# Softmax sums inverted once, on 64 columns, their inverses spread through DRAM

## The chip, the cores and the metric

The kernel runs on one core of a Trainium2 chip. Its time is the device time in microseconds of one execution; a version is judged by the median of several runs. A core has TensorE (PE in the profile), VectorE (DVE), ScalarE (ACT), GpSimd (POOL) and SyncE (SP). Here SP issues most of the transfers, POOL some, and ACT none.

## The reference, cut to what matters

The program is a transformer block on x of shape (16, 512, 128): attention with 16 heads of 8 columns and relative positions, then a mixture of 16 experts with one expert per token and a shared expert. What the change touches is the softmax's division:

```python
scores = (content + relative) / jnp.sqrt(jnp.float32(hd))
w = jax.nn.softmax(scores, axis=-1)
out = jnp.einsum('bhqk,bhkd->bhqd', w, v) + jnp.einsum('bhqk,qkd->bhqd', w, rpv)
out = out.transpose(0, 2, 1, 3).reshape(B, S, D)
return out @ Wo.T + bo
```

The kernel computes exponentials without dividing, multiplies them with the values, and sums each row's exponentials as a ninth column of the values. So for each head and query there are 8 rows of output and one sum; each of the 8 rows must be divided by the sum, before the projection with Wo.

## The kernel before, in words

Attention works on pairs of batch rows: turn i of 8 (`turns`, line 312) handles pair i in 128 slots, and each engine runs through the slots in its own written order (the functions `turn`). Slot number = 32 x query tile + 8 x key tile + 4 x batch row of the pair + part. In a slot PE makes one bank of scores (`scores`, L835 to L844), ACT takes its exponential (`exponentials`, L1113), and PE makes one bank of raw products for the next pair (`natural`, L818 and L820), of which DVE takes the row maxima (`row_max`, L1369). Scores go round two PSUM banks: the scores of a slot wait for the exponential two slots earlier (L829). The products, and the small jobs of preparing and finishing, share two other banks named mix, so PE waits for DVE's reading of the one used two jobs ago (`wait_for_bank`, L344). The products with the values (`values`, L863 and L870) come a key tile later, in groups of two or four slots.

SP stores the outputs of a query tile and their sums to DRAM, as opv_d (`store_o`, L552) and orl_d (L559), from copies that ACT makes (L1118) and DVE (L1383). A half is 256 queries of both batch rows of a pair, 512 columns, with 128 partitions = 16 heads x 8 rows. `load_o` (L561) brings a half back: oA and oB, the two parts of the output; oS, the sum of each head, read 8 times from DRAM so that each of the head's 8 partitions has it; and xr, the residual. Four transfers for each of two batch rows, all on semaphore o_ld.

`finish` on DVE (L1386) then goes through numbered steps: step 0 waits for o_ld and adds oB to oA (L1392); steps 1 to 4 take the reciprocal of oS, 128 columns each (L1395); step 5 multiplies oA by oS (L1400) and tells PE by O_rdy; PE's `finish`, step 0, projects with Wo into a mix bank (L880); step 6 and later are bias, layer norm, the router and the places of tokens. The slots of these steps are written out. Half 0 counts from slot 85 of its own turn, half 1 from slot 24 of the next turn (`FINISH`, L1955), and the tables `finish_at` (L1546) and `FINISH_PE` (L1949) add to that: before, step 0 of half 0 stands in slot 94, the reciprocals in 95 to 98, the product in 99, PE's projection in 100; of half 1 step 0 in slot 33, the reciprocals in 40 to 43, the product in 46, the projection in 49. `LOAD_O` (L1956) puts SP's loads in slots 79 and 16.

In the last turn there is no next pair, so no products for row maxima and no row maxima. SP then also loads the experts' weights (L585, L587). Half 1 of the last pair is finished after the turns, among the work of the shared expert (L1596).

Of the kernel before, what the change touches and what calls it, by code (L numbers as in the profile page):

```python
# [33 lines left out]
F32 = mybir.dt.float32  # L34
# [7 lines left out]
B, S, D = 16, 512, 128  # L42
H, HD = 16, 8
M = 128
NP = B // 2
# [36 lines left out]
def attention(nc, out, x, Wq, bq, Wk, bk, Wv, bv, Wo, bo, rel_k, rel_v, w_router, gate_up, down, w_gate, w_up, w_down):  # L82
    ctx = ExitStack()
    outer = ExitStack()

    def dram(name, shape, dt):
        return nc.dram_tensor(name, shape, dt, kind="Internal").ap()


    qt_d = dram("qt_d", [B * H, ROWS_HEAD, S], F16)  # L90
    qm_d = dram("qm_d", [B * H, HD, NU, len(TERMS), S], F16)
    qn_d = dram("qn_d", [B * P, NE8 * NT * 16], F16)
    kt_d = dram("kt_d", [B * H, ROWS_TERM, NT, 2, P], F16)
    vs_d = dram("vs_d", [B, P, NT, 2 * H * 9], F32)
    rvp_d = dram("rvp_d", [512, HD], F32)
    opv_d = dram("opv_d", [B * H, HD + 1, S], F32)
    orl_d = dram("orl_d", [B * H * HD, S], F32)
    xs_d = dram("xs_d", [SORTED * P, ROW], F32)
    ysh_d = dram("ysh_d", [SORTED * P, D], F32)
    x2T_d = dram("x2T_d", [UNITS, P, S], F32)  # L100

    with outer:
        def osb(name, shape, dt):
            return outer.enter_context(nc.sbuf_tensor(name, shape, dt))

        ident = osb("ident", [P, P], F32)
        sgu = osb("sgu", [P, 2 * F], F32)
        sdn = osb("sdn", [P, 2, D], F32)
        ones = osb("ones", [P, P], F32)
        iota_e = osb("iota_e", [P, E], F32)  # L110
        owner = osb("owner", [P, E], F32)
        WE = osb("WE", [P, E, 2 * F + 2 * D], F32)
        c15 = osb("c15", [P, NT], F32)

        moe_sem = {n: outer.enter_context(nc.semaphore(n)) for n in MOE_SEMS.split()}
        with ctx:
            attention_phase(nc, ctx, locals())
# [22 lines left out]
def attention_phase(nc, ctx, a):  # L140
    (x, Wq, bq, Wk, bk, Wv, bv, Wo, bo, rel_k, rel_v, w_router, w_gate, w_up, w_down) = (
        a[n] for n in "x Wq bq Wk bk Wv bv Wo bo rel_k rel_v w_router w_gate w_up w_down".split())
    (qt_d, qm_d, qn_d, kt_d, vs_d, rvp_d, opv_d, orl_d, xs_d, ysh_d, x2T_d) = (
        a[n] for n in "qt_d qm_d qn_d kt_d vs_d rvp_d opv_d orl_d xs_d ysh_d x2T_d".split())
    ident, sgu, sdn, ones, iota_e, owner, WE, c15 = (a[n] for n in "ident sgu sdn ones iota_e owner WE c15".split())
    gate_up, down, out, we_ld, scat = a["gate_up"], a["down"], a["out"], a["moe_sem"]["we_ld"], a["moe_sem"]["scat"]

    def sb(name, shape, dt=F32):
        return ctx.enter_context(nc.sbuf_tensor(name, shape, dt))
# [7 lines left out]
    def part_of_shared(start, *shape):  # L157
# [58 lines left out]
    ms = sb("ms", [P, 2, NT * 16], F16)  # L216

    oA, oB, oS = (sb(n, [P, S]) for n in ("oA", "oB", "oS"))
    xr = sb("xr", [P, NT, D])
    y = sb("y", [P, NT, D])  # L220
    st2 = sb("st2", [P, NT, 6])
# [71 lines left out]
             "x_ld0 x_ld1 xn_step xn_done xT_ps xnT_rdy q_ps q_ev k_ps k_read k_ev v_ps v_ev qsplit ksplit "  # L293
             "qs_st qn_st qm_step qm_rdy qm_st ks_st vs_st qb_done qn_ld0 qn_ld1 nat_ps mx_done ms_step ms_done ms_st "
             "qc_ld0 qc_ld1 kc_ld0 kc_ld1 kc_ld2 kc_ld3 s_done exp_done pv_done pv_ev rel_ev o_st "
             "o_ld o_step O_rdy op_ps ln_step x1_done xn2_done x2T_ps x2T_ev lg_ps lg_read lg_ev "
             "dve_passed pool_passed sp_passed root root2 top_step sg_done number_step sg_step xs_done oh_rdy cnt_ps cnt_read al_step spot_rdy z_st "
             "x2T_st unit_ld0 unit_ld1 unit_ld2 unit_ld3 unit_gu unit_silu unit_hid unit_dn unit_out unit_st0 unit_st1 unit_st2 unit_st3")
    s = {n: sem(n) for n in names.split()}
# [102 lines left out]
    def _(sp):  # L402
# [158 lines left out]
        def load_o(n, half):  # L561

            c = 2 * n + half
            sp.wait_ge(s["o_st"], O_STORES * (NT * n + 2 * half + 2))
            sp.sem_inc(s["sp_passed"], 1)
            at_least(sp, "op_ps", c)
            at_least(sp, "x1_done", c)
            sp.sem_inc(s["sp_passed"], 1)
            q = slice(S // 2 * half, S // 2 * (half + 1))
            for b2 in range(2):  # L570
                cols = slice(S // 2 * b2, S // 2 * (b2 + 1))
                rows = opv_d[bass.ds((2 * n + b2) * H, H)]
                sp.dma_start(oA[:, cols], rows[:, 0:HD, q]).then_inc(s["o_ld"], 16)
                sp.dma_start(oB[:, cols], orl_d[bass.ds((2 * n + b2) * P, P), q]).then_inc(s["o_ld"], 16)
                sp.dma_start(oS[:, cols], rows[:, HD:HD + 1, q].broadcast_to([H, HD, S // 2])).then_inc(s["o_ld"], 16)
                sp.dma_start(xr[:, 2 * b2:2 * b2 + 2, :], x[bass.ds(2 * n + b2, 1), q, :].rearrange("o (t p) d -> p (o t) d", p=P)).then_inc(s["o_ld"], 16)

        def load_experts():
# [463 lines left out]
    def _(act):  # L1042
# [72 lines left out]
        def outputs(n, t, b2):  # L1115
            act.wait_ge(s["pv_done"], SLOTS * n + 32 * (t + 1) - (0 if b2 else 4))
            at_least(act, "o_st", O_STORES * (NT * n + t))
            nc.scalar.copy(pv_s[:, b2].rearrange("p h q -> p (h q)"), pv[b2][:]).then_inc(s["pv_ev"], 1)  # L1118

        def finish(n, b2, step, mix):  # L1120
            c = 2 * n + b2
            if step == 0:
                act.wait_ge(s["x2T_ps"], c + 1)
                at_least(act, "lg_ps", c)
                at_least(act, "x2T_st", 16 * c)
                nc.scalar.copy(x2T[:], mix[:]).then_inc(s["x2T_ev"], 1)
            else:
                act.wait_ge(s["lg_ev"], c + 1)
                nc.scalar.activation(sg[:], lmax[:], ACT.Exp, scale=-1.0).then_inc(s["sg_done"], 1)
# [4 lines left out]
        def turn(i, prev, nxt, nxt2):  # L1134
            for slot in range(SLOTS):
# [7 lines left out]
                for half in range(2):  # L1143
                    if (nxt2 if half else nxt) and slot - 64 * half in prep_at:
                        step = prep_at[slot - 64 * half]
                        prep(i + 1 + half, 1 - half, step, bank("prepare", half, min(step, 2)))

                due = (slot,)
                if slots_together(slot, nxt) == 4:
                    due = range(slot - 3, slot + 1) if slot % 4 == 3 else ()  # L1150
# [88 lines left out]
    def _(dve):  # L1239
# [146 lines left out]
        def finish(n, half, step, mix):  # L1386
            c = 2 * n + half
            base = 12 * c
            if step == 0:
                dve.wait_ge(s["o_ld"], 128 * (c + 1))  # L1390
                plain = oA[:].rearrange("p (a n u) -> p a n u", n=P // NU, u=NU)
                nc.vector.tensor_tensor(plain, plain, oB[:].rearrange("p (a u n) -> p a n u", n=P // NU, u=NU), ALU.add).then_inc(s["o_step"], 1)  # L1392
            elif step < 5:
                cols = slice(P * (step - 1), P * step)
                ins = nc.vector.reciprocal(oS[:, cols], oS[:, cols])  # L1395
                if step == 4:
                    ins.then_inc(s["o_step"], 1)
            elif step == 5:
                dve.wait_ge(s["o_step"], 2 * c + 2)
                nc.vector.tensor_tensor(oA[:], oA[:], oS[:], ALU.mult).then_inc(s["O_rdy"], 1)  # L1400
            elif step == 6:
                dve.wait_ge(s["op_ps"], c + 1)
# [55 lines left out]
        def place_tokens(n, half, part, mix):  # L1458
# [83 lines left out]
            elif part == 27:  # L1542
                link(27, vec.tensor_tensor(owner[:], owner[:], below[0][:], ALU.subtract))

        prep_at = ({1: 0, 2: 1, 7: 2, 21: 3}, {-19: 0, -18: 1, -12: 2, 21: 3})
        finish_at = ({9: 0, 10: 1, 11: 2, 12: 3, 13: 4, 14: 5, 15: 6, 17: 7, 20: 8, 27: 9, 28: 10, 31: 11, 32: 12, 36: 13, 39: 14, 40: 15, 41: 16},  # L1546
                     {9: 0, 16: 1, 17: 2, 18: 3, 19: 4, 22: 5, 25: 6, 26: 7, 27: 8, 30: 9, 34: 10, 35: 11, 36: 12, 41: 13, 46: 14, 49: 15, 50: 16})
        place_at = ([(41, 0)] + [(42 + part, part) for part in range(1, PLACE_STEPS + 1)],
                    [(54, 0)] + [(54 + part // 2, part) for part in range(1, PLACE_STEPS + 1)])

# [403 lines left out]
OUTPUTS_AT = (5, 8)  # L1954
FINISH = (85, 24)  # L1955
LOAD_O = (79, 16)  # L1956
SCATTER_AT = (34, 98)
SCATTER_STEP = (4, 2)

# [42 lines left out]
```

## Time and profile before

| | |
|---|---|
| median of 3 runs | 1718.09 us (1711.2 to 1721.44) |
| the profiled execution | 1712.45 us, its span 1710.7 us |
| mean granted TensorE clock | 0.979 |
| busy share of the span | PE 91%, PEld 71%, DVE 73%, ACT 65%, POOL 31% |
| reciprocals of oS (L1395) | 64, 936 ns each (median) |

The profile is of one execution. Engines' busy times overlap, so a share says how much of the span an engine worked and not what the time hangs on; the chain of waits follows back from the last instruction what each step waited for. In a timeline a row is one instruction, or some of the same kind in a row (x4), with its start, its length and, in brackets, how long its engine had been idle and what ended that.

### The profile page before, as it was taken

To read this page: it belongs to the slowest core of one execution; us is meant where nothing else is said; L and a number is where in the kernel's file an instruction comes from. 1 tells how busy PE (TensorE), PEld (TensorE's weight loads), DVE (VectorE), ACT (ScalarE), POOL (GpSimd) and SP (SyncE) were. 2 spreads that over 40 slices of the span, in tenths; PEclk is the share of its full clock that TensorE was granted. 3 is DMA by queue.
4 is the path that set the end of the run, shared out by engine and by line. 5 is a ranking of instruction groups with operands and counts; after the bars stand their busy time and mean duration, and the time that the engine had idled before them with its cause. 6 is when DMAs were issued, how large, how long until landed. Compare 5 with 4: busy or idle time off the path is not lost.

```text
span 1710.7 us, 68389 instructions
## 1 busy us (share of the span) xinstructions
PE 1550.9 (91%) x28642; PEld 1208.3 (71%) x28642; DVE 1242.3 (73%) x3520; ACT 1116.2 (65%) x2053; POOL 530.1 (31%) x1090
## 2 busy tenths in 40 slices
PE   5889899999999999999999999999999989888882
PEld 2347777777777777777777877777777766558872
DVE  7996568787878787877787788877874344625875
ACT  4447667776777677767776777677756764337771
POOL 5522021323131313131314142313110213561556
PEclk8999999999999999999999999999999999999996
DMA  3478855765563456354635563546335734224551
GB/s 87 137 195 229 156 166 97 199 140 163 94 174 60 137 101 170 57 150 93 165 58 150 104 160 51 152 102 154 46 68 104 224 73 112 84 88 112 162 148 37
DMA packets 489140, 212.13 MB, mean 124 GB/s; under 512 B 330663, under 2 KB 462436, under 8 KB 488832
## 3 DMA queue, kind: packets, MB, share of 16 engines
q1 hardware_dynamic: 474112, 165.74, 43.4%
q0 software_dynamic: 14720, 42.03, 7.0%
q8 instruction: 225, 3.69, 0.9%
q14 instruction: 83, 0.68, 0.1%
HBM read 105.73 MB, written 102.85 MB: 122 GB/s over the span
## 4 chain that ended last, share of the span: by engine, by line
PE 65%; DVE 20%; SPq 6%; issue 5%; DMA 1%; ACT 1%; another core or an unknown queue 1%; ACTq 0%; POOL 0%; DVEq 0%; POOLq 0%
PE pv L863 11%; PE mix L818 11%; DVE mx L1369 10%; PE sc L838 7%; PE sc L844 7%; PE rel L870 6%; PE mix L820 6%; PE sc L1018 4%; PE sc L835 3%; DVE oS L1395 1%; SPq L559 1%; PE rel L971 1%; PE sc L961 1%; PE pv L962 1%; PE mix L880 1%
## 5 line engine op out<-in xcount | busy, mean ns | idle before, releaser
L1113 ACT ACTIVATE w<-sc,escale 128x512 f32<-128x512 f32 x1024 | 687.2, 688 | 363.4 <-PE sc L844 201.4
L1369 DVE TENSOR_REDUCE mx<-mix 128x1 f32<-128x512 f32 x960 | 643.0, 683 | 225.1 <-PE mix L820 212.7
L818 PE MATMUL mix<-WE 128*32 128x512 f16 (+1 forms) x1968 | 401.5, 400 | 35.7 <-DVE mx L1369 25.4
L863 PE MATMUL pv<-w,shared_part 128*9 128x128 f32 x8192 | 373.3, 274 | 3.2 <-issue 3.1
L820 PE MATMUL mix<-Wn,WE 128*32 128x384 f16 (+3 forms) x1968 | 296.7, 305 | 2.5 <-issue 2.5
L870 PE MATMUL rel<-w,shared_part 128*32 128x128 f32 x5120 | 259.2, 273 | 1.9 <-issue 1.9
L844 PE MATMUL sc<-shared_part,Wt 96*128 96x64 f16 x5120 | 258.3, 192 | 1.3 <-issue 1.3
L863 PEld LDWEIGHTS pv<-w,shared_part 128*9 128x9 f32 x8192 | 205.4, 91 | 75.8 <-issue 47.5
L838 PE MATMUL sc<-shared_part 104*128 104x128 f16 x2560 | 250.2, 219 | 3.4 <-DVE mx L1369 1.8
L838 PEld LDWEIGHTS sc<-shared_part 104*128 104x128 f16 x2560 | 180.0, 98 | 83.6 <-issue 31.5
L1098 ACT ACTIVATE WE<-qp,hmask 128x256 f16<-128x256 f16 x500 | 215.6, 498 | 23.5 <-PE sc L820 23.5
L844 PEld LDWEIGHTS sc<-shared_part,Wt 96*128 96x128 f16 x5120 | 212.7, 97 | 1.4 <-issue 1.4
L818 PEld LDWEIGHTS mix<-WE 128*32 128x32 f16 (+1 forms) x1968 | 144.1, 141 | 88.8 <-DVE mx L1369 68.9
L820 PEld LDWEIGHTS mix<-Wn,WE 128*32 128x32 f16 (+1 forms) x1968 | 160.7, 151 | 19.1 <-issue 4.1
L835 PE MATMUL sc<-shared_part 104*32 104x512 f16 x1536 | 156.5, 386 | 3.8 <-ACT w L1113 1.8
L870 PEld LDWEIGHTS rel<-w,shared_part 128*32 128x32 f32 x5120 | 154.9, 110 | 3.4 <-issue 2.2
L1842 POOL DMA_INDIRECT xs_d<-xs,spot_u x64 | 65.5, 1024 | 277.1 <-PE sc L835 140.7
L132 POOL TENSOR_TENSOR rtmp<-rstd 128x4 f32<-128x4 f32 x138 | 29.1, 211 | 341.4 <-DVE rstd L126 334.2
L1913 POOL DMA_INDIRECT out_dram<-shared_part,oidx x80 | 80.5, 1006 | 81.7 <-PE rel L1027 40.7
L1018 PE MATMUL sc<-shared_part 128*128 128x128 f32 x640 | 88.5, 282 | 19.0 <-ACT shared_part L1217 10.3
L1018 PEld LDWEIGHTS sc<-shared_part 128*128 128x128 f32 x640 | 79.5, 195 | 23.5 <-ACT shared_part L1217 13.0
L1769 POOL CAST qs<-WE 128x512 f16<-128x512 f32 x15 | 9.1, 609 | 238.2 <-ACT WE L1052 238.2
(248 smaller groups left out, 1957.2 us busy)
## 6 DMA issues: line engine op xcount, KB each, us to landing
qm_d<-ks POOLq DMA_DIRECT2D x48, 512.0 KB, 4.4
shared_part<-qm_d SPq DMA_DIRECT2D x32, 768.0 KB
kt_d<-ks SPq DMA_DIRECT2D x48, 256.0 KB
shared_part<-kt_d SPq DMA_DIRECT2D x128, 96.0 KB
xs_d<-zrow SPq DMA_DIRECT2D x5, 2056.0 KB
vs_d<-vst SPq DMA_DIRECT2D x16, 576.0 KB
shared_part<-vs_d SPq DMA_DIRECT2D x32, 288.0 KB
orl_d<-rel_s SPq DMA_DIRECT2D x512, 8.0 KB
```

Of the source, the lines that this page charges most:

```text
L818: nc.tensor.matmul(nat[rows, :], lq[:, rows], kn[b2][:, KEYS_AT[t]:KEYS_AT[t] + S], start=True, stop=False, skip_group_check=True)
L820: mm = nc.tensor.matmul(nat[rows, near], le[:, rows], Wn[:, x0:x0 + P * (last - first)], start=False, stop=True, skip_group_check=True)
L835: mm = nc.tensor.matmul(bank[keys, :], KC[j][:, b2, q8, 1, keys], qc[:, q8], start=True, stop=True, skip_group_check=True)
L838: nc.tensor.matmul(bank[:, P * g:P * g + P], KC[j][:, b2, g, 0, :], qc[:, g, :, 32 * q8:32 * q8 + 32], start=(g == 0), stop=False, skip_gr ...
L844: mm = nc.tensor.matmul(view[:, :, b, :], Wt[:, x0:x0 + P], qt[:, :, NB * q8 + b, :], start=False, stop=(b == NB - 1), skip_group_check=True)
L863: mm = nc.tensor.matmul(pv[b2][32 * g:32 * g + 9, P * hh:P * hh + P], VC[j][:, b2, 0 if near else 1, h, :], wt[:, :, b2, h, :], start=(j = ...
L870: mm = nc.tensor.matmul(rel[k // 4][32 * q32:32 * q32 + 32, P * (k % 4):P * (k % 4) + P], lv, wt[:, q32, :, :, NU * k:NU * k + NU], start= ...
L1018: mm = nc.tensor.matmul(gu[n % 2][:, c, :], we[n % RING][:, P * c:P * c + P], sT[n % 2], start=True, stop=True)
L1098: ins = nc.scalar.activation(Qb[half][:, :, h, :].rearrange("p e (t b) -> p e t b", t=2), src, ACT.Copy, scale=hmask[:, h:h + 1])
L1113: nc.scalar.activation(weights, products, ACT.Exp, scale=escale[:, 0:1]).then_inc(s["exp_done"], 1)
L1369: nc.vector.tensor_reduce(mx[:, k:k + 1], nat[:], AX.X, ALU.max).then_inc(s["mx_done"], 1)
L1913: pool.indirect_dma_start(out.rearrange("b s d -> (b s) d"), bass.IndirectOffsetOnAxis(ap=oidx[g % 2][:, k0 + k:k0 + k + 1], axis=0), og[g ...
```

## The change

For 15 of 16 halves the sums are loaded once, as 16 heads x 8 pieces of 32 columns for each batch row, so that two batch rows fill 64 columns of all 128 partitions (`sums`). DVE takes one reciprocal, of 64 columns (step 1, which now holds the wait for o_ld and comes before step 0). ACT stores these inverses to a new DRAM tensor inv_d, waits for that, and loads them back into oS, each head's row into its 8 partitions (`store_inverses`, `load_inverses`), in slots 92 and 96 for half 0 and 36 and 40 for half 1. The product (step 5) also waits for that load. Reciprocal and addition stand in slots 90 and 94 for half 0, 33 and 40 for half 1. The last half of all stays as it was.

```diff
@@ -95,6 +95,7 @@
     rvp_d = dram("rvp_d", [512, HD], F32)
     opv_d = dram("opv_d", [B * H, HD + 1, S], F32)
     orl_d = dram("orl_d", [B * H * HD, S], F32)
+    inv_d = dram("inv_d", [B * H, S], F32)
     xs_d = dram("xs_d", [SORTED * P, ROW], F32)
     ysh_d = dram("ysh_d", [SORTED * P, D], F32)
     x2T_d = dram("x2T_d", [UNITS, P, S], F32)
...
@@ -216,6 +217,8 @@
     ms = sb("ms", [P, 2, NT * 16], F16)
 
     oA, oB, oS = (sb(n, [P, S]) for n in ("oA", "oB", "oS"))
+    sums = [oS[:, 32 * b2:32 * b2 + 32] for b2 in range(2)]
+    inverses = [oS[:, 64 + 32 * b2:96 + 32 * b2] for b2 in range(2)]
     xr = sb("xr", [P, NT, D])
     y = sb("y", [P, NT, D])
     st2 = sb("st2", [P, NT, 6])
...
@@ -572,7 +575,10 @@
                 rows = opv_d[bass.ds((2 * n + b2) * H, H)]
                 sp.dma_start(oA[:, cols], rows[:, 0:HD, q]).then_inc(s["o_ld"], 16)
                 sp.dma_start(oB[:, cols], orl_d[bass.ds((2 * n + b2) * P, P), q]).then_inc(s["o_ld"], 16)
-                sp.dma_start(oS[:, cols], rows[:, HD:HD + 1, q].broadcast_to([H, HD, S // 2])).then_inc(s["o_ld"], 16)
+                if (n, half) == (NP - 1, 1):
+                    sp.dma_start(oS[:, cols], rows[:, HD:HD + 1, q].broadcast_to([H, HD, S // 2])).then_inc(s["o_ld"], 16)
+                else:
+                    sp.dma_start(sums[b2], rows[:, HD, q].rearrange("h (c k) -> h c k", c=HD)).then_inc(s["o_ld"], 16)
                 sp.dma_start(xr[:, 2 * b2:2 * b2 + 2, :], x[bass.ds(2 * n + b2, 1), q, :].rearrange("o (t p) d -> p (o t) d", p=P)).then_inc(s["o_ld"], 16)
 
         def load_experts():
@@ -1117,6 +1123,22 @@
             at_least(act, "o_st", O_STORES * (NT * n + t))
             nc.scalar.copy(pv_s[:, b2].rearrange("p h q -> p (h q)"), pv[b2][:]).then_inc(s["pv_ev"], 1)
 
+        def inverse_rows(n, half, b2):
+            return inv_d[bass.ds((2 * n + b2) * H, H), S // 2 * half:S // 2 * (half + 1)]
+
+        def store_inverses(n, half):
+
+            act.wait_ge(s["o_step"], 2 * (2 * n + half) + 1)
+            for b2 in range(2):
+                nc.scalar.dma_start(inverse_rows(n, half, b2).rearrange("h (c k) -> h c k", c=HD), inverses[b2]).then_inc(s["inv_st"], 16)
+
+        def load_inverses(n, half):
+
+            act.wait_ge(s["inv_st"], 32 * (2 * n + half + 1))
+            for b2 in range(2):
+                rows = inverse_rows(n, half, b2).rearrange("h (o q) -> h o q", o=1).broadcast_to([H, HD, S // 2])
+                nc.scalar.dma_start(oS[:, S // 2 * b2:S // 2 * (b2 + 1)], rows).then_inc(s["inv_ld"], 16)
+
         def finish(n, b2, step, mix):
             c = 2 * n + b2
             if step == 0:
@@ -1145,6 +1167,11 @@
                         step = prep_at[slot - 64 * half]
                         prep(i + 1 + half, 1 - half, step, bank("prepare", half, min(step, 2)))
 
+                for half in range(2):
+                    if (prev or half == 0) and slot == INVERSES_AT[half][0]:
+                        store_inverses(i - half, half)
+                    if (prev or half == 0) and slot == INVERSES_AT[half][1]:
+                        load_inverses(i - half, half)
                 due = (slot,)
                 if slots_together(slot, nxt) == 4:
                     due = range(slot - 3, slot + 1) if slot % 4 == 3 else ()
@@ -1387,16 +1414,22 @@
             c = 2 * n + half
             base = 12 * c
             if step == 0:
-                dve.wait_ge(s["o_ld"], 128 * (c + 1))
+                if (n, half) == (NP - 1, 1):
+                    dve.wait_ge(s["o_ld"], 128 * (c + 1))
                 plain = oA[:].rearrange("p (a n u) -> p a n u", n=P // NU, u=NU)
                 nc.vector.tensor_tensor(plain, plain, oB[:].rearrange("p (a u n) -> p a n u", n=P // NU, u=NU), ALU.add).then_inc(s["o_step"], 1)
-            elif step < 5:
+            elif step < 5 and (n, half) == (NP - 1, 1):
                 cols = slice(P * (step - 1), P * step)
                 ins = nc.vector.reciprocal(oS[:, cols], oS[:, cols])
                 if step == 4:
                     ins.then_inc(s["o_step"], 1)
+            elif step == 1:
+                dve.wait_ge(s["o_ld"], 128 * (c + 1))
+                nc.vector.reciprocal(oS[:, 64:128], oS[:, 0:64]).then_inc(s["o_step"], 1)
             elif step == 5:
                 dve.wait_ge(s["o_step"], 2 * c + 2)
+                if (n, half) != (NP - 1, 1):
+                    dve.wait_ge(s["inv_ld"], 32 * (c + 1))
                 nc.vector.tensor_tensor(oA[:], oA[:], oS[:], ALU.mult).then_inc(s["O_rdy"], 1)
             elif step == 6:
                 dve.wait_ge(s["op_ps"], c + 1)
@@ -1543,8 +1576,8 @@
                 link(27, vec.tensor_tensor(owner[:], owner[:], below[0][:], ALU.subtract))
 
         prep_at = ({1: 0, 2: 1, 7: 2, 21: 3}, {-19: 0, -18: 1, -12: 2, 21: 3})
-        finish_at = ({9: 0, 10: 1, 11: 2, 12: 3, 13: 4, 14: 5, 15: 6, 17: 7, 20: 8, 27: 9, 28: 10, 31: 11, 32: 12, 36: 13, 39: 14, 40: 15, 41: 16},
-                     {9: 0, 16: 1, 17: 2, 18: 3, 19: 4, 22: 5, 25: 6, 26: 7, 27: 8, 30: 9, 34: 10, 35: 11, 36: 12, 41: 13, 46: 14, 49: 15, 50: 16})
+        finish_at = ({5: 1, 9: 0, 14: 5, 15: 6, 17: 7, 20: 8, 27: 9, 28: 10, 31: 11, 32: 12, 36: 13, 39: 14, 40: 15, 41: 16},
+                     {9: 1, 16: 0, 22: 5, 25: 6, 26: 7, 27: 8, 30: 9, 34: 10, 35: 11, 36: 12, 41: 13, 46: 14, 49: 15, 50: 16})
         place_at = ([(41, 0)] + [(42 + part, part) for part in range(1, PLACE_STEPS + 1)],
                     [(54, 0)] + [(54 + part // 2, part) for part in range(1, PLACE_STEPS + 1)])
 
@@ -1954,6 +1987,7 @@
 OUTPUTS_AT = (5, 8)
 FINISH = (85, 24)
 LOAD_O = (79, 16)
+INVERSES_AT = ((92, 96), (36, 40))
 SCATTER_AT = (34, 98)
 SCATTER_STEP = (4, 2)
```

## Rows read from the trace of the kernel before

**Rows 1.** The page, part 1: busy time, share of the span, instructions.
```profile
PE 1550.9 (91%) x28642; PEld 1208.3 (71%) x28642; DVE 1242.3 (73%) x3520; ACT 1116.2 (65%) x2053; POOL 530.1 (31%) x1090
```

**Rows 2.** The page, part 4: the chain that ended last, by engine.
```profile
PE 65%; DVE 20%; SPq 6%; issue 5%; DMA 1%; ACT 1%; another core or an unknown queue 1%; ACTq 0%; POOL 0%; DVEq 0%; POOLq 0%
```

**Rows 3.** Line 1395 alone: ns minimum/median/maximum, first and last start in us.
```profile
L1395 DVE RECIPROCAL oS<-oS x64: 883/936/947, 248.0 to 1455.9; 128x128 f32<-128x128 f32 x64
```

**Rows 4.** Line 1400 alone: who waited for it (us, times).
```profile
  PE mix L880: 13.6, 8
```

**Rows 5.** Waits, 411.4 to 424 us: us in total, times, longest us.
```profile
PE mix L880 <- DVE oA L1400: 1.4, 1, 1.4
...
PEld mix L818 <- DVE mx L1369: 0.4, 1, 0.4
```

**Rows 6.** Timeline of PE and DVE, 411.4 to 424 us: start, us.
```profile
413.41 0.39 PE L838 MATMUL sc<-shared_part 104*128 104x128 f16 x4
...
421.87 0.67 DVE L1400 TENSOR_TENSOR oA<-oA,oS 128x512 f32<-128x512 f32 x1
...
422.69 1.13 PE L880 MATMUL mix<-woT,oA 128*128 128x128 f32 x8 [1.40 <-DVE oA L1400]
```

**Rows 7.** Line 1392 alone: its engine's idle time before it (us, times).
```profile
  DMA xr<-in_L_attn_x_dram: 34.1, 2
```

**Rows 8.** Line 575 alone, the issues of oS's loads on SP.
```profile
L575 SPq DMA_DIRECT2D oS<-opv_d x32: 520/554/1501, 228.5 to 1446.2; - x32
```

**Rows 9.** Timeline of ACT, 411.4 to 424 us.
```profile
411.44 0.69 ACT L1113 ACTIVATE w<-sc,escale 128x512 f32<-128x512 f32 x1 [2.16 <-PE sc L844]
412.32 0.69 ACT L1113 ACTIVATE w<-sc,escale 128x512 f32<-128x512 f32 x1 [0.19 <-PE sc L844]
...
416.58 1.29 ACT L1113 ACTIVATE w<-sc,escale 128x512 f32<-128x512 f32 x2 [1.81 <-PE sc L835]
```

**Rows 10.** Windows; the last three columns are granted clock, DMA share, GB/s.
```profile
411.00:415.00 4.00, 4.00 (x79) 3.25 (x80) 2.77 (x4) 2.75 (x4) 2.97 (x2) 1.00 0.00 0
417.00:419.00 2.00, 2.00 (x60) 1.52 (x52) 2.00 (x4) 0.87 (x2) 1.05 (x1) 1.00 1.00 369
```

**Rows 11.** The page, part 6: DMA issues, KB each, median us to landing.
```profile
WE<-in_L_attn_x_dram SPq DMA_DIRECT2D x16, 256.0 KB, 4.5
...
x2T_d<-x2T SPq DMA_DIRECT2D x16, 256.0 KB, 2.0
```

**Rows 12.** The chain in order of time, 1386 to 1393 us: start, us, what.
```profile
1388.96 3.80 DMA xr<-in_L_attn_x_dram
```

**Rows 13.** Timeline of ACT and PE, 502 to 522 us, half 1 of pair 1.
```profile
510.15 0.58 ACT L1118 COPY pv_s<-pv 128x512 f32<-128x512 f32 x1
510.61 1.39 ACT L1113 ACTIVATE w<-sc,escale 128x512 f32<-128x512 f32 x2
...
511.53 0.39 PE L838 MATMUL sc<-shared_part 104*128 104x128 f16 x4
```

**Rows 14.** Timeline of DVE in the last turn.
```profile
1334.71 1.08 DVE L1392 TENSOR_TENSOR oA<-oA,oB 128x512 f32<-128x512 f32 x1 [21.27 <-DMA xr<-in_L_attn_x_dram]
...
1392.78 1.12 DVE L1392 TENSOR_TENSOR oA<-oA,oB 128x512 f32<-128x512 f32 x1 [12.84 <-DMA xr<-in_L_attn_x_dram]
```

**Rows 15.** Timeline of ACT in the last turn, slots 36 and 37.
```profile
1332.72 1.26 ACT L1113 ACTIVATE w<-sc,escale 128x512 f32<-128x512 f32 x2 [1.00 <-PE sc L844]
```

**Rows 16.** Timeline of PE in the last turn, half 0's projection.
```profile
1398.07 2.04 PE L880 MATMUL mix<-woT,oA 128*128 128x128 f32 x8 [3.93 <-DVE oA L1400]
```

**Rows 17.** Windows, columns as in Rows 10, the last turn.
```profile
1398.00:1402.00 4.00, 3.93 (x44) 3.15 (x48) 1.85 (x6) 1.16 (x2) 0.52 (x1) 0.50 0.00 0
```

**Rows 18.** Timeline of SP: issues in a row, us for all of them.
```profile
416.67 1.91 SPq L506 DMA_DIRECT2D qt_d<-ms  x2
...
503.85 3.83 SPq L524 DMA_DIRECT2D shared_part<-qt_d  x4
...
508.29 5.21 SPq L506 DMA_DIRECT2D qt_d<-ms  x2
```

More of the change, by code:

```diff
@@ L142, in attention_phase @@
         a[n] for n in "x Wq bq Wk bk Wv bv Wo bo rel_k rel_v w_router w_gate w_up w_down".split())
-    (qt_d, qm_d, qn_d, kt_d, vs_d, rvp_d, opv_d, orl_d, xs_d, ysh_d, x2T_d) = (
-        a[n] for n in "qt_d qm_d qn_d kt_d vs_d rvp_d opv_d orl_d xs_d ysh_d x2T_d".split())
+    (qt_d, qm_d, qn_d, kt_d, vs_d, rvp_d, opv_d, orl_d, inv_d, xs_d, ysh_d, x2T_d) = (
+        a[n] for n in "qt_d qm_d qn_d kt_d vs_d rvp_d opv_d orl_d inv_d xs_d ysh_d x2T_d".split())
     ident, sgu, sdn, ones, iota_e, owner, WE, c15 = (a[n] for n in "ident sgu sdn ones iota_e owner WE c15".split())
@@ L295, in attention_phase @@
              "qc_ld0 qc_ld1 kc_ld0 kc_ld1 kc_ld2 kc_ld3 s_done exp_done pv_done pv_ev rel_ev o_st "
-             "o_ld o_step O_rdy op_ps ln_step x1_done xn2_done x2T_ps x2T_ev lg_ps lg_read lg_ev "
+             "o_ld o_step inv_st inv_ld O_rdy op_ps ln_step x1_done xn2_done x2T_ps x2T_ev lg_ps lg_read lg_ev "
              "dve_passed pool_passed sp_passed root root2 top_step sg_done number_step sg_step xs_done oh_rdy cnt_ps cnt_read al_step spot_rdy z_st "
```

## The prediction, before the changed kernel was run

> **What bounds the kernel now.** I read the busy line first, then the chain of waits, then the reciprocal's own line, then one turn in order of time. TensorE (PE) is busy 91% of the span, VectorE (DVE) 73%, ScalarE (ACT) 65% [rows 1], and the chain that ended last runs for 65% on PE and for 20% on DVE [rows 2]. So DVE time is worth something only where PE waits for it; the 49 us of DVE that the change takes away (below) are not 49 us of span.
>
> The edited work has two places in the 128 slots of a turn. Half 0 is finished in slots 90 to 100 of its own turn, half 1 in slots 33 to 49 of the next. The reciprocals of oS take 936 ns each, 64 of them [rows 3]. PE waits for the product of line 1400 that follows them 8 times, 13.6 us in all [rows 4]. The stretch 411.4 to 424 us, half 0 of the second turn, shows how: PE comes to the output projection (L880) and waits 1.4 us for that product, after 0.4 us of waiting for a row maximum that stood behind a reciprocal [rows 5]. The product runs from 421.87, PE goes on at 422.69 [rows 6]. The same two waits stand in each of turns 0 to 6: seven times 1.4 is 9.8, and the eighth is 3.9 us, in the last turn, which comes below. In half 1 the projection comes three slots after the product, and none of the eight waits is there.
>
> **What it removes.** Of 16 halves 15 lose four 128-column reciprocals, 15 x 4 x 0.936 = 56 us of DVE, and gain one of 64 columns. No row shows that size; it lies between half of one of 128 (0.47) and a whole one (0.94). I take 0.5, as a reciprocal's time should go with its columns: 7.5 us, so 49 us less DVE work. What PE can gain of it is 1.4 + 0.4 = 1.8 us in each of seven halves 0, 12.6 us, and little in half 1.
>
> **What it adds, half 0.** DVE's wait for the loads moves from slot 94 to slot 90. Of 16 such waits only two ever cost idle time, both in the last turn [rows 7], and the loads get lighter, so I put it at nothing (were that cover gone, DVE would hold the row maxima, and PE with them, one for one). ACT issues two stores after the exponential of slot 92 and two loads after that of slot 96. An issue took SyncE (SP) a median of 0.55 us, 0.52 to 1.5 [rows 8]; ACT has none in this trace, I take 0.55, with the gaps 1.15 us for a pair. Queued behind a pair is the next exponential, and PE needs it two slots on: that of slot 93 starts 0.88 us after that of slot 92 and ends at 413.01 [rows 9], and PE begins the scores of slot 95 at 413.41 [rows 6], 0.40 us later. If ACT's sequencer issues while the exponential before is still running, the next is 1.2 - 0.88 = 0.3 us late and PE does not notice; if it waits for it to end, the next is 1.0 late and PE loses 0.6. I take the first: two exponentials of 0.69 us fit in 1.29 [rows 9], so the sequencer runs ahead of the work.
>
> The stores land before slot 96. DMA is idle from 411 to 415 us [rows 10]; from issue to landing a 256 KB store took 2.0 us and a 256 KB load 4.5 [rows 11], which I take as the ends; slot 96 begins 5.1 us after slot 92 [rows 9]. The loads are issued from 416.7, the second from 417.3, while SP's stores fill the DMA engines [rows 10]. From 2.0 to 4.5 us again; I take 3.4, near the 3.8 us of the nearest row, the last of eight 128 KB loads [rows 12]. They land at 420.7. Without reciprocals the product could start at 420.1 (1.8 us before 421.87); now it starts at 420.7, and PE gains 1.2 us. Ends: all landed by 420.1, a gain of 1.8; landed at 421.8 with 0.6 us lost behind ACT, a loss of 0.6. Seven of them: **-8.4 us (-12.6 to +4)**.
>
> **Half 1**, turns 1 to 6. The store pair behind slot 36 hides as in slot 92. The load pair of slot 40 stands behind an exponential and the copy of pv_s at 510.15, so the next exponential, at 510.61 before, starts at 511.45 and ends at 512.1; PE wants it for scores that began at 511.53 [rows 13]. That is 0.6 us of PE, less 0.1 for lighter DVE work. The inverses then have five slots to land in, and nothing waits for them. Ends: -0.4 us if ACT hides it all, +1.8 if issues don't overlap. Six of them: **+3 us (-2 to +11)**.
>
> **Last turn.** No row maxima run here, slots are shorter, and the loads come late: DVE waits 21 us for those of half 1 of pair 6, until 1334.71, and 12.8 us for those of half 0 of pair 7, until 1392.78 [rows 14]. Before, only DVE and the projection waited. Now ACT stands in front of its store until DVE's reciprocal is done, with all exponentials behind it and PE behind those. Slot 36's exponential starts at 1332.72 and slot 37's right behind it [rows 15], at 1333.3; the inverses exist at 1335.2, two issues end at 1336.4, so slot 37's is 3.1 us late. The loads carry 224 KB less of 1 MB and may land up to 1.4 us sooner: I take 2.4 us. SP's later stores and loads hang on copies behind this exponential, so it stays in the end time. In slot 92 the same: landed at 1392.78, inverses at 1393.3, stores issued until 1394.5, landed about 1396.7, exponentials 93 to 96 until 1396.9, the second load issued at 1397.5, landed at 1400.9, product until 1401.5, PE at 1401.7 instead of 1398.07 [rows 16]: 3.6 us. The eight matmuls behind that wait took 2.04 us against 1.13 in turn 1 [rows 6, 16], with a granted clock of 0.50, the 1.2 GHz level, from 1398 to 1402 [rows 17], after an idle PE; I expect that before and after alike. Ends, with landings of 2.0 and 4.5 us: +3 and +10. **+6 us.** The last half of all keeps its old form.
>
> **Sum.** -8.4 + 3 + 6 = +0.6 us on the profiled execution's own 1712.45 us. That execution lies inside the runs shown, 5.6 us under their median of 1718.09; on the median it gives 1718.7, so 1719. A measurement of this kernel can tell about 0.5% from no change, 8.6 us.
>
> **Rivals.**
> 1. *ACT's issues are held up by SP's* (slower). Place: slots 36, 40 and 96, where SP is issuing too. Its issues are long there: 3.83 us for four at 503.85, 5.21 for two at 508.29, 1.91 for two at 416.67 [rows 18]. If the two engines share what makes a transfer's descriptors, each ACT issue waits for one of SP's: 2 x 0.96 in slot 36; 0.7 and 2.6 in slot 40; 2 x 0.95 in slot 96, which brings the product to 422.5, 1.8 us later than forecast. That is 6 x 5.2 + 7 x 1.8 = 44 us if SP holds it for the whole of its issue, 22 if for half: about 1741. It decides as soon as an ACT issue lasts over 0.9 us. For it: SP's issues do stretch where DMA is full. Against: that may be SP's own queue alone.
> The Trainium skill (Perfetto Trace Analysis, section "DMA Instruction — HWDGE (DVE, Sync)") has one block for making descriptors, locked for exclusive use by the sequencer that issues. No row of before can show that. By this rule rival 1 is the outcome, without it the forecast.
> 2. *The wait is only renamed* (slower). In half 0 the inverses land at 421.9 or later, PE waits as long as before, and half 1 and the last turn are left: +9, 1727. For it: DMA is full from 417 to 419 us [rows 10]. Against: it takes 4.5 us of landing, the longest row.
> The Trainium skill (DMA: Bandwidth & Descriptors, section "Queues, rings and completion order") has each DMA engine go round its queues packet by packet, so that a second queue doesn't stand behind all that the first one holds. No run here shows it yet; by it this rival is the weaker one.
> 3. *Full gain* (faster). The loads land within 2.8 us, seven times 1.8; half 1 hides; the last turn costs 3: -12.6 + 0 + 3 = -9.6, 1708. For it: DVE never idled for the earlier halves' loads [rows 7]. Against: the same full DMA engines.
>
> **Numbers.** Forecast 0.38, rival 1 0.25, rival 2 0.12, rival 3 0.25: faster 0.25, same 0.38, slower 0.37. The range goes from 1705, rival 3 with half 1's lower end, to 1745, which holds rival 1's half price and leaves out its full one.
>
> **What would show it.** Right: PE's wait before L880 in half 0 falls from 1.4 us to about 0.2; ACT's issues take 0.55 us each and overlap the exponential before; in the last turn gaps open before the exponentials of slots 37 and 93; turns 0 to 6 get about 1 us shorter, the last 6 longer. Wrong: ACT issues of over 1 us beside SP's (rival 1), a wait before L880 as long as before, now ended by a DMA (rival 2), or turns shorter by 2 us with a last turn no more than 3 longer (rival 3).

## The result: 0.6% slower, and where the profile after shows it

The changed kernel took 1726.55 us (median; 1720.41 to 1732.70) beside 1714.74 us for the kernel before on the same chip: a ratio of 1.0063, 95% interval [1.0047, 1.0079], or +10.8 us [8.1 to 13.5] of 1714.7. The forecast was "no change", +0.6 us; the range holds the time, but the sum is 10 us short and the result lies outside the 0.5% (8.6 us) called no change.

The page after, parts 1 and 4: busy time by engine, and the chain that ended last.

```profile
PE 1552.7 (90%) x28642; PEld 1205.0 (70%) x28642; DVE 1202.7 (70%) x3475; ACT 1116.2 (65%) x2053; POOL 530.6 (31%) x1090
...
PE 69%; DVE 16%; issue 5%; DMA 3%; SPq 2%; ACT 2%; ACTq 1%; another core or an unknown queue 1%; POOL 1%; DVEq 0%; POOLq 0%
```

Against [rows 1, 2] DVE has 40 us less to do (49 were forecast; the reciprocals' own durations fell by 48, but neighbouring instructions overlap in the profile), and its share of the chain fell from 20 to 16%. DMA, ACT and ACT's queue (ACTq), 2% together before, are 6% now: the chain goes through the new transfers. The longest of their pieces on it is a store of inverses in the last turn:

```profile
1345.52 6.62 DMA inv_d<-oS
```

The tile oS after: its instructions (ns minimum/median/maximum), what ended its engines' idle time, and who waited for it (us, times).

```profile
L1133 ACTq DMA_DIRECT2D inv_d<-oS x30: 551/594/2423, 245.4 to 1408.1; - x30
L1140 ACTq DMA_DIRECT2D oS<-inv_d x30: 559/594/2399, 250.7 to 1413.4; - x30
...
L1428 DVE RECIPROCAL oS<-oS x15: 534/542/553, 242.7 to 1406.9; 128x64 f32<-128x64 f32 x15
...
  DMA xr<-in_L_attn_x_dram: 31.9, 2
  DMA oS<-inv_d: 16.6, 7
...
  PE mix L886: 9.0, 8
  ACT w L1119: 8.2, 2
```

The 64-column reciprocal takes 0.54 us (0.5 was taken). PE's wait for the product fell only from 13.6 to 9.0 us [rows 4]. Two waits are new: DVE's product for the inverses' loads, 16.6 us (12.2 of them in the last turn), and ACT for the reciprocal, 8.2 us, twice, both in the last turn. ACT's issues have a median of 0.59 us, but a maximum of 2.4.

Half 0 of the second turn, answering to [rows 6, 9, 10]: ACT, then DVE and PE, then windows (the last three columns are granted clock, DMA share, GB/s).

```profile
413.31 0.69 ACT L1119 ACTIVATE w<-sc,escale 128x512 f32<-128x512 f32 x1 [2.16 <-PE sc L850]
413.32 1.22 ACTq L1133 DMA_DIRECT2D inv_d<-oS  x2
414.58 2.11 ACT L1119 ACTIVATE w<-sc,escale 128x512 f32<-128x512 f32 x3 [0.58 <-PE sc L850]
418.49 0.69 ACT L1119 ACTIVATE w<-sc,escale 128x512 f32<-128x512 f32 x1 [1.80 <-PE sc L841]
418.66 2.04 ACTq L1140 DMA_DIRECT2D oS<-inv_d  x2
420.75 0.69 ACT L1119 ACTIVATE w<-sc,escale 128x512 f32<-128x512 f32 x1 [1.57 <-issue]
```

```profile
423.84 0.69 DVE L1433 TENSOR_TENSOR oA<-oA,oS 128x512 f32<-128x512 f32 x1 [0.82 <-DMA oS<-inv_d]
...
424.68 1.13 PE L886 MATMUL mix<-woT,oA 128*128 128x128 f32 x8 [0.93 <-DVE oA L1433]
```

```profile
417.00:419.00 2.00, 2.00 (x68) 1.77 (x60) 1.21 (x5) 0.51 (x1) 0.00 (x0) 1.00 0.95 300
419.00:421.00 2.00, 1.91 (x56) 1.33 (x48) 1.23 (x2) 0.43 (x2) 1.06 (x1) 1.00 1.02 368
```

The stores go as forecast: issued from 0.01 us after the exponential begins, 1.22 us for the pair, the next exponential 1.27 us after the one before it. The loads do not. They are issued into full DMA engines (shares of 0.95 and 1.02); the pair takes 2.04 us, the next exponential starts 2.26 us after slot 96's, and the product, which waits for the data, starts at 423.84. The product starts 5.35 us after the exponential of slot 96; before it was 5.29 (416.58 to 421.87) [rows 6, 9]. The four reciprocals are gone, and the product is as late as it was. In turns 2 to 6 it starts 4.8 to 6.0 us after that exponential, in turn 0 alone 3.9 for 5.4 before.

Half 1 (turn 3, slots 36 to 42): ACT, and the issues of SP beside it.

```profile
679.66 2.09 ACTq L1133 DMA_DIRECT2D inv_d<-oS  x2
681.80 0.69 ACT L1119 ACTIVATE w<-sc,escale 128x512 f32<-128x512 f32 x1 [1.46 <-PE sc L850]
...
685.29 0.56 ACTq L1140 DMA_DIRECT2D oS<-inv_d  x1
685.79 0.58 ACT L1124 COPY pv_s<-pv 128x512 f32<-128x512 f32 x1
685.88 0.62 ACTq L1140 DMA_DIRECT2D oS<-inv_d  x1
686.55 1.27 ACT L1119 ACTIVATE w<-sc,escale 128x512 f32<-128x512 f32 x2 [0.18 <-issue]
```

```profile
678.54 3.99 SPq L527 DMA_DIRECT2D shared_part<-qt_d  x4
...
683.08 4.94 SPq L509 DMA_DIRECT2D qt_d<-ms  x2
```

SP's two issues, those of [rows 18], last from 683.08 to 688.02, the first alone until 687.37, and both of ACT's, 0.56 and 0.62 us, lie inside that first one. So ACT does not wait for SP's issue to end: rival 1 is out as it was put. The Trainium skill (Perfetto Trace Analysis, section "DMA Instruction — HWDGE (DVE, Sync)") describes descriptor making as locked for the issuing sequencer; if so, these rows show that it is not held for the issue's whole length.

The last turn, ACT and DVE:

```profile
1343.06 0.69 ACT L1119 ACTIVATE w<-sc,escale 128x512 f32<-128x512 f32 x1 [1.00 <-PE sc L850]
1344.64 1.43 ACTq L1133 DMA_DIRECT2D inv_d<-oS  x2
1346.12 0.69 ACT L1119 ACTIVATE w<-sc,escale 128x512 f32<-128x512 f32 x1 [2.37 <-issue]
...
1349.87 0.69 ACT L1119 ACTIVATE w<-sc,escale 128x512 f32<-128x512 f32 x1 [1.25 <-PE sc L850]
...
1352.16 1.23 ACTq L1140 DMA_DIRECT2D oS<-inv_d  x2
1353.43 2.10 ACT L1119 ACTIVATE w<-sc,escale 128x512 f32<-128x512 f32 x3 [2.40 <-PE sc L850]
```

```profile
1344.06 0.55 DVE L1428 RECIPROCAL oS<-oS 128x64 f32<-128x64 f32 x1 [19.30 <-DMA xr<-in_L_attn_x_dram]
...
1355.83 0.69 DVE L1433 TENSOR_TENSOR oA<-oA,oS 128x512 f32<-128x512 f32 x1 [5.24 <-DMA oS<-inv_d]
```

ACT stands for the reciprocal of 1344.06, as forecast, and a second time at slot 40 until its stores have landed (the loads' issue at 1352.16 ends that wait), 7.5 us after they were issued; that second stand was in no term.

Over the trace, by the starts of the exponentials in stretches of 16 slots: half 1 (slots 32 to 48 of turns 1 to 6) costs +8.7 us, half 0 (slots 96 to 112 of turns 0 to 6) gains 0.8, the last turn costs 5.3. A trace is one execution; the runs below have the price of each part.

### The profile page after: what moved, and what is told of

Same layout as the page of the kernel before. It is cut to its first block, busy times and chain, and to the rows that moved or that the text cites. A ratio compares the mean times of both kernels' runs of the same rounds, so it can differ in the third digit from the quotient of the medians.

```text
span 1725.1 us, 68419 instructions
## 1 busy us (share of the span) xinstructions
PE 1552.7 (90%) x28642; PEld 1205.0 (70%) x28642; DVE 1202.7 (70%) x3475; ACT 1116.2 (65%) x2053; POOL 530.6 (31%) x1090
## 4 chain that ended last, share of the span: by engine, by line
PE 69%; DVE 16%; issue 5%; DMA 3%; SPq 2%; ACT 2%; ACTq 1%; another core or an unknown queue 1%; POOL 1%; DVEq 0%; POOLq 0%
PE pv L869 12%; PE mix L824 11%; DVE mx L1396 8%; PE sc L844 7%; PE sc L850 7%; PE rel L876 7%; PE mix L826 6%; PE sc L1024 4%; PE sc L841 4%; ACT w L1119 1%; PE sc L967 1%; PE mix L886 1%; PE pv L968 1%; PE rel L977 1%; DMA oS<-inv_d 1%
## 5 line engine op out<-in xcount | busy, mean ns | idle before, releaser
L1024 PE MATMUL sc<-shared_part 128*128 128x128 f32 x640 | 87.5, 280 | 18.2 <-ACT shared_part L1244 12.2
```

The source lines that it names most:

```text
L1024: mm = nc.tensor.matmul(gu[n % 2][:, c, :], we[n % RING][:, P * c:P * c + P], sT[n % 2], start=True, stop=True)
```

## The experiments

Times are as ratios to the kernel before on the same chip, and in us of 1714.7. Eleven of the twelve kernels are the changed one with a condition, `once(n, half)`, where its new form is used (elsewhere the old one, in its old slots), and with other slots or transfers.

**Half 0 alone; half 1 alone; all but the last turn.**

```diff
+def once(n, half):
+    return half == 0 and n < NP - 1        # e1_half0_only
+    return half == 1 and n < NP - 2        # e2_half1_only
+    return 2 * n + half < 2 * NP - 3       # e3_last_turn_old
```

> The new form in the seven halves 0 of turns 0 to 6 alone; halves 1 and the last turn keep the form of before. Theory A (in half 0 the loads of the inverses land late because the DMA engines are full from slot 96 on, and eat what the reciprocals gave; the loss sits in half 1 and in the last turn): within 3 us of before, 0 to -3 us; waits of 0.7 to 1.7 us at the projection in turns 1 to 6 and none in turn 0, as in the changed kernel. Theory B (half 0 loses too, by issues of ScalarE that hold up its exponentials): +3 to +6 us.

> The new form in the six halves 1 of turns 1 to 6 alone. Theory A: +7 to +10 us over before, as slots 32 to 48 of turns 1 to 6 are 8.7 us longer in the changed kernel, by second issues of a pair of 1.0 to 2.4 us and waits of ScalarE for the stores in slot 40. Theory B: +2 to +4 us, the rest of the changed kernel's loss lying in half 0.

> The new form in all of turns 0 to 6, the form of before for the two halves that are finished in the last turn. Theory A: the changed kernel less 4 to 6 us (its last turn is 5.4 us longer than before), so +6 to +8 us over before. If the last turn's delay is given back after it, no faster than the changed kernel: +11 us.

Measured: 0.9990 [0.9968, 1.0012], -1.7 us; 1.0031 [1.0007, 1.0054], +5.3 us; 1.0029 [1.0009, 1.0049], +5.0 us. Half 0 alone gains nothing that its interval tells from zero, though PE's wait before the projection is 0.4 to 1.0 us in turns 1 to 6 of its trace, and 1.3 to 1.4 before. Half 1 alone costs five microseconds, fewer than the 7 to 10 expected. With the last turn's two chunks in the old form (a chunk is a half, counted 0 to 15 over the pairs) about 5.8 of the 10.8 us go, and 5.0 are left where 6 to 8 were expected.

**The last turn's two chunks, each alone.**

```diff
+    return 2 * n + half == 2 * NP - 3      # e10_chunk13_only
+    return 2 * n + half == 2 * NP - 2      # e11_chunk14_only
```

> The new form in chunk 13 alone (second half of pair 6, whose steps stand in the first half of the last turn), everything else as before. The prediction's term for it was 2.4 us. Theory A (the store meets DMA engines full with the last turn's loads, and ScalarE stands at slot 40 until it has landed): the inverse is ready about 1 us after the exponential of slot 36, the store lands 5 to 7 us after its issue, ScalarE stands 2 us or more at slot 40, and the time is 3 to 6 us over before, all of it in slots 32 to 48 of the last turn. Rival (the last turn's 5 us come from chunk 14 alone, or from other turns' shift against the transfers): within 1.5 us of before.

> The new form in chunk 14 alone (first half of the last pair, in the second half of the last turn, slots 92 to 99). The prediction's term for it was 3.6 us. Theory A: its load meets the same full DMA engines and lands 6 us or more after its issue, the product waits for it, and PE's projection with it, but the last turn's exponentials run on without row maxima to wait for: 0 to 4 us over before. Rival (chunk 13 carries the whole of the last turn's loss): within 1 us of before.

Measured: 1.0025 [1.0007, 1.0043], +4.3 us; 1.0017 [0.9999, 1.0035], +2.9 us. ACT with chunk 13 alone:

```profile
1333.63 0.69 ACT L1119 ACTIVATE w<-sc,escale 128x512 f32<-128x512 f32 x1 [1.01 <-PE sc L850]
1336.04 1.27 ACTq L1133 DMA_DIRECT2D inv_d<-oS  x2
1337.36 0.69 ACT L1119 ACTIVATE w<-sc,escale 128x512 f32<-128x512 f32 x1 [3.04 <-issue]
...
1341.12 0.69 ACT L1119 ACTIVATE w<-sc,escale 128x512 f32<-128x512 f32 x1 [1.25 <-PE sc L850]
...
1343.06 1.23 ACTq L1140 DMA_DIRECT2D oS<-inv_d  x2
1344.34 1.26 ACT L1119 ACTIVATE w<-sc,escale 128x512 f32<-128x512 f32 x2 [2.06 <-issue]
```

The two stands of ACT, 3.04 us for the reciprocal and its issues and 2.06 for the stores and the loads' issues, show again; not all of it stays in the end time.

ACT and DVE with chunk 14 alone:

```profile
1396.54 1.26 ACT L1119 ACTIVATE w<-sc,escale 128x512 f32<-128x512 f32 x2 [5.45 <-issue]
```

```profile
1403.78 0.69 DVE L1433 TENSOR_TENSOR oA<-oA,oS 128x512 f32<-128x512 f32 x1 [6.86 <-DMA oS<-inv_d]
```

Here my reason was wrong though the size held, in an interval that reaches zero: the loads landed 2.6 us after the second issue began, not 6 or more. What the trace shows is ACT standing 5.45 us in slot 92 for the late sums, which makes slots 80 to 96 6.4 us longer; slots 96 to 112 give 5.3 us of that back, as PE no longer waits there as long.

**What of half 1 is ACT's issues.** The kernel before, with a second half's issues and their wait added on ACT, and no one waiting for the data. The old loads of oS stay, so that it moves more bytes than the change does.

```diff
+                if 0 < i < NP - 1 and slot == 36:
+                    extra_stores(i - 1)     # two of ident into inv_d
+                if 0 < i < NP - 1 and slot == 40:
+                    extra_loads(i - 1)      # wait for them, two inv_d -> DRAM
```

> The kernel before, to which ScalarE gets in turns 1 to 6 the four issues of a second half and their wait, and nothing else of the change: at slot 36 two stores of 16 KB, at slot 40 a wait for them and two broadcast loads of the same rows (128 rows of 1 KB each, into DRAM); no engine waits for what they bring, and VectorE keeps its four inversions of 512 columns. The text's own sum of half 1 had 0.6 us for a half from these issues. Theory A (the loss in the second half is ScalarE's time: issues, stretched second issues and the wait for the stores): 4 to 8 us slower than before, +0.7 to +1.4 in each of turns 1 to 6, all of it in slots 32 to 48. Rival C (the loss is VectorE's new order, or a product that comes late): within 2 us of the kernel before.

Measured: 1.0025 [1.0007, 1.0044], +4.3 us, with +3.8 us in slots 32 to 48 of turns 1 to 6. The issues:

```profile
L1126 ACTq DMA_DIRECT2D inv_d<-ident x12: 566/612/1467, 335.6 to 1185.6; - x12
L1134 ACTq DMA_DIRECT2D spare_d<-inv_d x12: 572/604/1545, 341.0 to 1190.7; - x12
```

DVE does here all its old work, and the cost is that of half 1 (+5.3) within the intervals: ACT's issues alone make it, and rival C is not needed. By slot, the mean of turns 1 to 6 is +0.3 us around slot 36 and +0.35 around slot 40: both pairs cost, not the load pair alone. But within each the cost is that of a stretched second issue. Where the second store's issue took 0.61 to 0.63 us (three halves), slot 40 came -0.2 to +0.2 us late, counted from slot 36; where it took 0.84 to 1.47 (three), +0.3 to +0.9. Where the second load's took 0.62 to 0.63 (four), slots 40 to 48 got under 0.1 us longer; where it took 1.52 and 1.55, 0.85 and 0.98.

**Half 1's issues where ACT idles**: stores behind slot 35, one load (both batches' inverses side by side in DRAM) behind slot 43.

```diff
-INVERSES_AT = ((92, 96), (36, 40))
+INVERSES_AT = ((92, 96), (35, 43))         # e7_half1_moved
-            for b2 in range(2):
-                rows = inverse_rows(n, half, b2)...
-                nc.scalar.dma_start(oS[:, S // 2 * b2:...], rows)
+            rows = inv_d[bass.ds((2 * n + half) * H, H)]...broadcast_to([H, HD, S])
+            nc.scalar.dma_start(oS[:], rows)
```

> The new form in the second half of pairs 0 to 5 alone, with the stores issued behind the exponential of slot 35 and one load behind that of slot 43, behind each of which ScalarE stands idle in the kernel before. Theory A (ScalarE's issues and its wait for the stores are the loss, where an exponential that PE needs next stands behind them): the +5.4 us of the same half at slots 36 and 40 falls to between -1 and +2, 1713 to 1717; no issue over 0.7 us, and no wait of ScalarE for the stores. Rival C (VectorE's new order is the loss): still +4 to +6. Rival D (the load is now too late for the product at slot 46): +2 to +5, with a wait of the product for DMA in most halves.

Measured: 0.9999 [0.9980, 1.0019], -0.2 us: no cost is left that the interval [-3.4, +3.3 us] shows, and DVE's new order, kept here, is not the loss. In the trace most of it is gone: slots 35 to 48 of turns 1 to 6 are 2.0 us longer than before, 5.1 with half 1 alone in the change's slots, and -0.1 to +1.7 in the seven kernels that leave half 1 of these turns as it was. "No issue over 0.7 us" was wrong: the second store is stretched in five of six halves (the pair below is the longest, 3.43 us with a second issue of 2.85; the other four second issues take 1.31 to 1.80), but behind an exponential after which ACT idles; only the longest still leaves the exponentials behind it late, by 1.2 us at slot 40. The single load's issue is never stretched.

```profile
502.61 3.43 ACTq L1133 DMA_DIRECT2D inv_d<-oS  x2
```

**Half 0 at the change's own slots, with one load of 256 KB for two of 128 KB.**

```diff
+    return half == 0 and n < NP - 1        # e5_half0_one_load, one load as above
```

> The new form in the first half of pairs 0 to 6 alone, at the change's own places (stores at slot 92, load at slot 96), but with the 256 sums' inverses of both batches laid side by side in DRAM, so that one load of 256 KB takes the place of two of 128 KB. Theory A (an issue is stretched only by the transfer that stands ahead of it on ScalarE's own queue and is not yet handed out): the load's issue, which now has only stores long landed ahead of it, takes 0.55 to 0.65 us in all 7 halves, where the second issues took 1.45 to 2.01 with two loads; the load still lands 3 to 5 us after it, since the DMA engines are full there, and the time is 1710 to 1715, as with two loads or up to 2 less. Rival B (ScalarE's issue waits for SyncE's): the one issue is stretched as often as the second was, over 1.0 us in 3 or more of the 7 halves.

Measured: 0.9979 [0.9964, 0.9994], -3.6 us. Its loads:

```profile
L1139 ACTq DMA_DIRECT2D oS<-inv_d x7: 560/560/572, 246.6 to 1257.0; - x7
```

At most 0.572 us, where in turns 1 to 6 of the kernel with half 0 alone and two loads the second took 1.45 to 2.01 in the same slot: here an issue is stretched only with a load issued just ahead of it on ACT's queue; rival B, SP as the cause, is out. The load is still late: in turns 1 to 5 DVE idles before the product, which starts 4.6 to 5.4 us after the load's issue begins, and PE's wait in turns 1 to 6 is 0.4 to 1.7 us. Whether one load for two also saves time is not settled: -3.6 and -1.7 us overlap in their intervals.

**Half 0 earlier**: inversion at slot 89, stores behind 91, loads behind 94; then one load, with the product a slot or two sooner.

```diff
+INVERSES_AT = ((91, 94), (36, 40))
+        once_at = ({4: 1, 9: 0, 14: 5, ...   # e4_half0_early, product at slot 99
+        once_at = ({4: 1, 9: 0, 13: 5, ...   # e12_half0_product98, one load
+        once_at = ({4: 1, 9: 0, 12: 5, ...   # e9_half0_product97, one load
```

> As the run with half 0 alone, but reciprocal in slot 89, stores behind slot 91, loads behind slot 94, before SyncE's stores fill the DMA engines. Theory A: second issues of 0.62 us, landing 2.6 to 3.0 us after the second issue begins, no wait for DMA ahead of the product, the wait of 1.4 us at the projection gone and the 0.4 us before it: -9 to -12 us against before. If the projection's wait is not what the end hangs on: within 2 us of before.

> As the kernel with both halves moved, but with the second half as before: first half alone, inversion at slot 89, stores behind 91, one load behind 94, product at slot 98. It tells what the moved second half is worth. Theory A (the product at slot 46 never waited for the inversions that ended late, so the second half has nothing to gain): the same as with both moved or up to 2 us less, 7 to 10 us under before. Rival (the saved 3 us of VectorE in the second half carry part of the gain of both moved): 4 to 6 us under before.

> The first half alone (pairs 0 to 6) with the inversion at slot 89, stores behind slot 91, one load behind slot 94, and the product at slot 97, where VectorE waits for PE before a row maximum; the second half and the last turn as before. Theory A (the gain of a first half is PE's wait ahead of the projection, whole when the inverses land before the product's place): PE's wait of 0.35 to 0.59 us that is left with the product at slot 98 goes to under 0.1 us, each half gives 1.3 to 1.6 us: 9 to 12 us under before, 1704 to 1707. Rival (the load now lands too late for the earlier place, or PE waits for something else there): 4 to 8 under.

Measured: 0.9964 [0.9944, 0.9985], -6.2 us; 0.9950 [0.9932, 0.9968], -8.6 us; 0.9954 [0.9934, 0.9973], -7.9 us. The first and the last were expected at -9 to -12. ACT, DVE and then PE in the second turn with the product at slot 97:

```profile
413.71 0.56 ACTq L1139 DMA_DIRECT2D oS<-inv_d  x1
...
414.58 0.69 ACT L1119 ACTIVATE w<-sc,escale 128x512 f32<-128x512 f32 x1 [0.19 <-PE sc L850]
...
417.08 1.29 ACT L1119 ACTIVATE w<-sc,escale 128x512 f32<-128x512 f32 x2 [1.81 <-PE sc L841]
```

```profile
418.74 0.68 DVE L1432 TENSOR_TENSOR oA<-oA,oS 128x512 f32<-128x512 f32 x1
```

```profile
421.55 1.16 PE L886 MATMUL mix<-woT,oA 128*128 128x128 f32 x8
```

Two slots sooner, and the load is through before the DMA engines fill (it lands at 416.92); neither the product nor PE waits, and ACT's next exponential waits for PE alone. But the whole wait gone gives 1.1 us for a half, by the exponentials' starts, not the 1.3 to 1.6 expected: they are 1.6 us sooner at slot 101, and 0.5 us of that is lost again by slot 112. The product at slot 98 leaves PE a wait of 0.33 to 0.47 us and gives 0.9. The three ratios' intervals overlap.

**Both halves moved**: half 0 with the product at slot 98, half 1 at slots 35 and 43, one load each.

```diff
+INVERSES_AT = ((91, 94), (35, 43))
+    return 2 * n + half < 2 * NP - 3       # e8_both_moved
```

> The new form in chunks 0 to 12: in the first half the inversion at slot 89, stores behind slot 91, one load behind 94 and the product a slot earlier, at 98 (ahead of the row maximum of slot 99); in the second half as in the kernel with that half moved alone; the last turn's two chunks as before. Theory A: the first half gives its 6 us (measured with it alone) and up to 3 more from the product that no longer stands behind the row maximum, so that PE's wait ahead of the projection falls from 0.5 to under 0.2 us; the second half gives -1 to +2: 1704 to 1710, faster than both kernels. Rival: the inverse of the first half and the load of the second meet other transfers and the sum is lost: 1712 to 1718.

Measured: 0.9940 [0.9917, 0.9963], -10.3 us. PE's wait before the projection of half 0 is 0.3 to 0.6 us in turns 1 to 6, not under 0.2. This is the fastest median ratio, but its interval overlaps that of half 0 alone (-8.6): whether the moved second half gives anything is not settled. Either beats both kernels.

## Why the prediction was right in its range and wrong in its sum

The parts run alone add up to the whole: -1.7 (half 0) + 5.3 (half 1) + 4.3 (chunk 13) + 2.9 (chunk 14) = 10.8 us, as measured for all together. Each is uncertain by 3 to 4 us, so that so close a sum is luck. The range held because it was drawn for half the price of rival 1, which was not the cause. Turns 0 to 6 were to get about 1 us shorter each; in the trace each is about 1 to 3 us longer.

- **Half 0, -8.4 forecast, -1.7 [-5.5, +2.1] measured.** This step failed, and it is the largest miss. Its landing was wrong: 3.4 us after a second issue that begins 0.6 us after the first. In turn 1 the pair took 2.04 us and the data came 5.2 us after the first issue began, 4.0 in the forecast. In turns 1 to 6 the product that waits for the loads starts 4.2 to 5.4 us after the second issue begins, in five of the six later than the 4.5 of my upper end. Full DMA engines were in the text [rows 10], but the price was read from a load in the last turn [rows 12], not from one in this place. This was rival 2, given 0.12; that its time of 1727 is the measured one is in part luck, as it took half 1 for cheaper than it is.
- **The ceiling of 1.8 us a half was also too high.** With all waiting gone a half gives 1.1 us, so the "full gain" of rival 3 was nearer 8 than 12.6 us.
- **Half 1, +3 forecast, +5.3 [1.2, 9.3] measured.** That an exponential comes late behind ACT's issues was right, as the added issues alone show, but not where the time comes from. The forecast took 0.6 us a half for the load pair at its plain length; with the issues alone such a pair costs under 0.1 us. The store pair of slot 36, put at nothing, costs -0.2 to +0.2 us at that length. What costs is the stretched second issue of either pair, up to 2.4 us in the changed kernel, which no term had: 3.6 of the 3.9 us that slots 36 to 48 lose in the trace of the added issues. That +3 is near +5.3 is luck.
- **Last turn, +6 forecast, 5.8 by the kernel without it, 4.3 + 2.9 by its chunks.** Right in size, with two differences from the working. In the changed kernel slot 37's exponential is 2.5 us late, as worked out (2.4), and the second stand at slot 40, which the text lacks, comes on top. With chunk 14 alone ACT stands in slot 92 as worked out, and the projection starts 3.7 us later (3.6), counted from the exponential of slot 80; but its low clock, expected to stay, did not (below), which gives 0.9 us back.
- **ACT's issue, 0.55 us and overlapping, a pair 1.15 (measured 1.22).** Right for a first or a single issue; what was missing is the stretch of a second.
- **Rival 1**, at 1741: its sign, ACT issues of over 1 us, did come, in 12 of 60, but on second issues alone. It fell by the rows of turn 3, and by the single loads.

## What to carry to other kernels

Before counting a saving, price what brings the data in its stead in the very slots where it will be issued: with loads issued into full DMA engines, half 0's 22 us less of DVE's reciprocals gave nothing that can be told from zero (-1.7 us); with one load, issued two slots sooner, and the product a slot sooner they gave about 8.6. An issue on a busy engine's queue is work of that engine: put it behind an instruction after which the engine idles, issue one transfer rather than two in a row, and leave out the places (here the last turn) where its operand comes late and everything queues behind it.

## What the runs showed of the hardware

- The first issue of a pair on ACT took 0.54 to 0.63 us in all 152 pairs of the thirteen kernels, whatever SP or the DMA engines did; the second took 0.55 to 2.85 us, over 1 us in 12 of the 30 pairs of the changed kernel. Single loads (40 in five kernels) never took over 0.58 us. That it is the queue's own backlog that holds the second is the reading that fits; nothing measured the queue itself.
- The last turn's projection had run at a granted clock of 0.50 (the 1.2 GHz level) behind a wait of 3.93 us [rows 16, 17], and I expected the same after. It ran at full clock behind a wait of 0.40 us:

```profile
1416.98 1.13 PE L886 MATMUL mix<-woT,oA 128*128 128x128 f32 x8 [0.40 <-DVE oA L1433]
```

```profile
1402.00:1408.70 6.70, 2.25 (x64) 1.88 (x60) 1.68 (x6) 0.69 (x1) 0.00 (x0) 0.88 0.29 84
1408.70:1415.00 6.30, 5.34 (x92) 3.83 (x96) 0.49 (x1) 3.33 (x5) 0.98 (x1) 0.59 0.11 27
1415.00:1418.00 3.00, 2.54 (x48) 1.82 (x40) 0.69 (x1) 1.88 (x3) 1.44 (x2) 1.00 0.26 90
```

PE is busy 2.25 of 6.70 us while ACT stands for the sums; the clock is 0.59 in the next stretch and 1.00 again at the projection. The low clock came ahead of the projection this time; its eight matmuls took 1.13 us instead of 2.04, part of what slots 96 to 112 give back.
